# A selective scan in chunks of 127 positions instead of 122, running on across four directions; two token norms by pieces

**Trace summary.** How to read it: one execution, slowest core, us unless ns; L and a number is a source line. 1 busy time by engine, 2 the same in 40 slices (tenths; PEclk the granted TensorE clock), 3 DMA queues, 4 the chain that set the end, 5 groups by cost and what they waited for, 6 DMA issues and landing times. The chain is left out here.

```text
span 2481.5 us, 31625 instructions
## 1 busy us (share of the span) xinstructions
PE 2128.1 (86%) x8970; PEld 1307.4 (53%) x8970; DVE 2051.9 (83%) x5348; ACT 1793.3 (72%) x2412; POOL 1477.1 (60%) x1371
## 2 busy tenths in 40 slices
PE   6588888888898889889888888888887995599995
PEld 3245455455455545545545555555554552499972
DVE  7389999999999999999999999999994597633336
ACT  2298888888888888888888888888992543333346
POOL 3567887788688778879877877877876000000001
PEclk9789999999999999999999999999999997799996
DMA  2331121222122112212211221221211100003010
GB/s 67 130 68 42 36 55 40 45 46 55 36 45 52 41 36 55 56 30 51 51 35 37 59 53 24 59 50 26 41 24 53 29 1 19 19 1 79 1 50 29
DMA packets 229024, 107.02 MB, mean 43 GB/s; under 512 B 193379, under 2 KB 224923, under 8 KB 227416
## 3 DMA queue, kind: packets, MB, share of 16 engines
q1 hardware_dynamic: 228576, 104.36, 18.2%
q0 software_dynamic: 112, 0.53, 0.1%
q10 hardware_dynamic: 168, 0.12, 0.0%
HBM read 74.74 MB, written 30.21 MB: 42 GB/s over the span
## 5 line engine op out<-in xcount | busy, mean ns | idle before, releaser
L481 PE MATMUL n_ps_s<-s_u,s_tri 123*123 123x384 f32 (+1 forms) x2432 | 1071.5, 529 | 154.2 <-DVE s_u L773 151.7
L773 DVE SCALAR_TENSOR_TENSOR s_u<-s_phi,n_bc,n_ps_s 123x192 f32<-123x192 f32 x2432 | 882.6, 402 | 82.6 <-PE n_ps_s L481 82.6
L763 DVE SCALAR_TENSOR_TENSOR s_u<-s_u,n_bc,n_ps_x 122x192 f32<-122x192 f32 x2432 | 883.5, 402 | 9.0 <-ACT s_u L569 5.1
L671 POOL TENSOR_TENSOR n_half<-s_u 122x384 f32<-122x384 f32 x608 | 613.4, 1020 | 301.5 <-DVE s_u L773 295.9
L552 ACT ACTIVATE s_phi<-n_ps_z 123x512 f32<-123x512 f32 x912 | 530.2, 595 | 140.6 <-PE n_ps_z L451 136.1
L481 PEld LDWEIGHTS n_ps_s<-s_u,s_tri 123*123 123x123 f32 (+1 forms) x2432 | 378.1, 193 | 393.3 <-issue 201.4
L564 ACT ACTIVATE s_u<-s_phi,s_eps 122x1024 f32<-122x1024 f32 x456 | 522.3, 1145 | 0.0
L569 ACT ACTIVATE s_u<-s_u 122x1024 f32<-122x1024 f32 x456 | 465.5, 1057 | 0.0
L451 PEld LDWEIGHTS n_ps_z<-n_ad,n_z 96*123 96x123 bf16 x1824 | 245.2, 145 | 340.0 <-issue 169.5
L451 PE MATMUL n_ps_z<-n_ad,n_z 96*123 96x256 bf16 x1824 | 364.6, 292 | 32.3 <-ACT s_phi L552 10.4
L675 POOL TENSOR_TENSOR n_half<-n_half 122x384 f32<-122x384 f32 x304 | 319.5, 1051 | 11.9
(11 more groups left out here) (205 smaller groups left out, 2325.1 us busy)
## 6 DMA issues: line engine op xcount, KB each, us to landing
n_z<-zc_scratch SPq DMA_DIRECT2D x912, 45.8 KB, 2.6
zc_scratch<-n_parts SPq DMA_DIRECT2D x48, 366.0 KB, 3.1
n_xg<-xi_scratch SPq DMA_DIRECT2D x15, 732.0 KB, 4.5
s_tw<-in_tw SPq DMA_DIRECT2D x8, 648.0 KB, 4.7
xi_scratch<-s_phi SPq DMA_DIRECT2D x3, 1152.0 KB, 4.2
xi_scratch<-s_u SPq DMA_DIRECT2D x3, 1152.0 KB, 8.2
p_ti<-in_ti SPq DMA_DIRECT2D x8, 432.0 KB, 3.8
zc_scratch<-n_parts SPq DMA_DIRECT2D x12, 274.5 KB, 2.7
```

Of the source, the lines that this page charges most:

```text
L481: nc.tensor.matmul(ps_s[0:ROWS + 1, i % 3, 0:2 * E], s.tri[0:n, :], xs[0:n, j % B, p * 2 * E:(p + 1) * 2 * E], start=True, stop=True).then ...
L671: p_.tensor_tensor(half[:, i, :], x[:, 0:2 * E], x[:, 2 * E:4 * E], ALU.add).then_inc(halved, 1)
L763: ins = v_.scalar_tensor_tensor(by_gd(xs[0:ROWS, j % B, n * E:(n + 1) * E]), by_state(gs[0:ROWS, j % 2, :], n), scalar(j, ROWS, 0, n), by_ ...
L773: ins = v_.scalar_tensor_tensor(by_gd(xs[0:ROWS + 1, j % B, n * E:(n + 1) * E]), by_state(phi[0:ROWS + 1, j % PR, :], n), scalar(j, ROWS + ...
```

**Old kernel.**

| | us |
|---|---|
| time, median of 3 (2484.15 to 2488.64) | 2484.43 |
| the profiled execution's own time | 2484.16 |
| its span | 2481.5 |
| PE busy (matmul) | 2128.1 (86%) |
| DVE busy (VectorE) | 2051.9 (83%) |
| ACT busy (ScalarE) | 1793.3 (72%) |
| POOL busy (GpSimd) | 1477.1 (60%) |

**Task.**

```python
xs = jnp.stack([xf, xf[..., ::-1], xt, xt[..., ::-1]], axis=1)
...
dlt = jax.nn.softplus(dlt)
dA = dlt[..., None] * A_log[None, :, :, None, :]
phi = jnp.exp(-jnp.cumsum(dA, axis=3))
dbx = dlt[..., None] * jnp.swapaxes(b, 2, 3)[:, :, None] * xs[..., None]
h = phi * jnp.cumsum(dbx / (phi + 1e-12), axis=3)
y = jnp.einsum('bkdln,bknl->bkdl', h, c) + Ds[None, :, :, None]
```

**Modification.** A chunk has 127 positions. The four directions lie on one line of positions, direction k beginning at k x 2318, so that a direction begins inside the last chunk of the one before it, at row 32, 64 or 96, after a gap of 14 empty positions. That gives 73 chunks and 146 steps. In such a border chunk the decay matmul is made once for each band of rows with its direction's matrix, the triangle is replaced by a border matrix that does not carry the sum over, and the preparation, loads and additions are cut into runs of one direction. The sum over the states uses two buffers instead of four, with the same number of additions. In the token norms the mean of a piece follows its centering by four pieces; one table set is loaded ahead; the root of the spectral block's variance is computed as exp(-0.5 ln), and the weights of the next stage are prepared between the norm's pieces.

The diff, cut to its core:

```diff
-ROWS = 122
-NCH = -(-L // ROWS)
+ROWS = 127
+BEGIN = [k * ((L // ROWS) * ROWS + 32) for k in range(K)]
+NCH = -(-(BEGIN[-1] + L) // ROWS)
 GCH = 4
-GPK = -(-NCH // GCH)
 GW = GCH * ROWS
-NG = K * GPK
-KSTEPS = B * NCH
-STEPS = K * KSTEPS
+NG = -(-NCH // GCH)
+STEPS = B * NCH
+
+
+def runs(lo, hi):
+
+    spans = [(k, max(lo, BEGIN[k]), min(hi, BEGIN[k] + L)) for k in range(K)]
+    return [(k, a - BEGIN[k], e - a, a - lo) for k, a, e in spans if a < e]
+
+
+def gaps(lo, hi):
+
+    edges = [0] + [c for _, _, n, at in runs(lo, hi) for c in (at, at + n)] + [hi - lo]
+    return [(a, e - a) for a, e in zip(edges[::2], edges[1::2]) if a < e]
...
+        last_chunk = [(BEGIN[k] + L - 1) // ROWS for k in range(K)]
+        borders = last_chunk[:-1]
+
+        def bands(c):
+
+            pieces = [(k, at) for k, _, _, at in runs(c * ROWS, (c + 1) * ROWS)]
+            if len(pieces) == 1:
+                return [(pieces[0][0], 0, ROWS + 1)]
+            (k, _), (k1, r) = pieces
+            return [(k, 0, r)] + ([(k1, r, 2 * r), (k1, 2 * r, ROWS + 1)] if r == 32 else [(k1, r, ROWS + 1)])
...
                         pos = 2 * q + h
                         gd = (pos + (8 if a % B else 0)) % GD
-                        mm = nc.tensor.matmul(ps_z[0:ROWS + 1, i % 2, h * N * DE:(h + 1) * N * DE],
-                                              zt[:, a % ZR, pos, :], ad[:, a // KSTEPS % 2, gd, :],
-                                              start=True, stop=True)
+                        for k, r0, r1 in bands(chunk_of(a)):
+                            mm = nc.tensor.matmul(ps_z[r0:r1, i % 2, h * N * DE:(h + 1) * N * DE],
+                                                  zt[:, a % ZR, pos, r0:r1], ad[:, k % 2, gd, :],
+                                                  start=True, stop=True)
...
-                nc.tensor.matmul(ps_s[0:ROWS + 1, i % 3, 0:2 * E], s.tri[0:n, :],
+                tri = s.tri
+                if chunk_of(j) in borders:
+                    pe.wait_ge(border_in, 16 * (borders.index(chunk_of(j)) + 1))
+                    tri = s.border
+                nc.tensor.matmul(ps_s[0:ROWS + 1, i % 3, 0:2 * E], tri[0:n, :],
                                  xs[0:n, j % B, p * 2 * E:(p + 1) * 2 * E], start=True, stop=True).then_inc(tri_mm, 1)
 
...
             def halve(j, i):
                 if j and i == 0:
                     pool.wait_ge(quad_done, j)
+                if i >= 2:
+                    pool.wait_ge(half_step.sem, half_step.n)
                 pool.wait_ge(w_done, 8 * j + 2 * i + 2)
                 x = xs[0:ROWS, j % B, i * 4 * E:(i + 1) * 4 * E]
-                p_.tensor_tensor(half[:, i, :], x[:, 0:2 * E], x[:, 2 * E:4 * E], ALU.add).then_inc(halved, 1)
-
-            def add_halves(j, i):
-                pool.wait_ge(halved, 4 * j + i + 2)
-                half_step.inc(p_.tensor_tensor(half[:, i, :], half[:, i, :], half[:, i + 1, :], ALU.add))
+                p_.tensor_tensor(half[:, min(i, 1), :], x[:, 0:2 * E], x[:, 2 * E:4 * E], ALU.add).then_inc(halved, 1)
+
+            def add_half(j, i):
+                pool.wait_ge(halved, 4 * j + i + 1)
+                half_step.inc(p_.tensor_tensor(half[:, 0, :], half[:, 0, :], half[:, 1, :], ALU.add))
 
             def add_quads(j):
+                pool.wait_ge(halved, 4 * (j + 1))
                 pool.wait_ge(half_step.sem, half_step.n)
                 if j >= 2:
                     pool.wait_ge(y_mm, j // B)
                 lo = HALF if j % B else 0
                 two = lambda i: half[:, i, :].rearrange("p (m d) -> p m d", m=2)
-                p_.tensor_tensor(quad[:, j % B, :, lo:lo + E], two(0), two(2), ALU.add).then_inc(quad_done, 1)
+                p_.tensor_tensor(quad[:, j % B, :, lo:lo + E], two(0), two(1), ALU.add).then_inc(quad_done, 1)
...
                 if real(s_):
                     halve(s_, 0)
                     halve(s_, 1)
+                    add_half(s_, 1)
                     halve(s_, 2)
-                    add_halves(s_, 0)
+                    add_half(s_, 2)
                     halve(s_, 3)
-                    add_halves(s_, 2)
...
+    order = [("center", p) for p in range(AHEAD)]
+    for p in range(n_p):
+        order += [("mean", p)] + ([("center", p + AHEAD)] if p + AHEAD < n_p else [])
+    at = {it: i for i, it in enumerate(order)}
+
     def tensor(pe):
         pe.wait_ge(s.norm_in, 32)
-        for i in range(2 * n_p):
-            p = i % n_p
+        for i, (kind, p) in enumerate(order):
             if i >= 8:
-                pe.wait_ge(copied if i - 8 < n_p else logged, (i - 8) % n_p + 1)
-            if i >= n_p:
+                freed, q = order[i - 8]
+                pe.wait_ge(copied if freed == "center" else logged, q + 1)
+            if kind == "mean":
                 pe.wait_ge(squared, p + 1)
-            nc.tensor.matmul(ps[:, i % 8, 0:PIECE], (s.center if i < n_p else s.mean)[:, :],
-                             cut(src if i < n_p else sq, p), start=True, stop=True).then_inc(mm_done, 1)
-
-    def scalar(act):
-        for p in range(n_p):
+            nc.tensor.matmul(ps[:, i % 8, 0:PIECE], (s.center if kind == "center" else s.mean)[:, :],
+                             cut(src if kind == "center" else sq, p), start=True, stop=True
+                             ).then_inc(centered if kind == "center" else mean_done, 1)
+
+    def scalar(act, extra=None):
+        act.preload_act_table_set("natural_log_exp_and_others")
+
+        def square(p):
             act.wait_ge(copied, p + 1)
             nc.scalar.activation(cut(sq, p), cut(xc, p), ACT.Square).then_inc(squared, 1)
-        for q in range(2):
-            for p in range(q * n_p // 2, (q + 1) * n_p // 2):
-                act.wait_ge(mm_done, n_p + p + 1)
-                nc.scalar.activation(cut(rstd, p), ps[:, (n_p + p) % 8, 0:PIECE], ACT.Ln,
-                                     bias=s.eps[0:C, 0:1]).then_inc(logged, 1)
-            act.wait_ge(logged, (q + 1) * n_p // 2)
-            for r in range(2 * q, 2 * q + 2):
-                part = slice(r * T // 4, (r + 1) * T // 4)
-                nc.scalar.activation(rstd[:, part], rstd[:, part], ACT.Exp, scale=-0.5).then_inc(rstd_done, 1)
-
-    def vector(dve):
-        for p in range(n_p):
-            dve.wait_ge(mm_done, p + 1)
-            nc.vector.tensor_copy(cut(xc, p), ps[:, p % 8, 0:PIECE]).then_inc(copied, 1)
-        dve.wait_ge(copied, n_p)
-        for r in range(4):
-            part = slice(r * T // 4, (r + 1) * T // 4)
+
+        def log(p):
+            act.wait_ge(mean_done, p + 1)
+            nc.scalar.activation(cut(rstd, p), ps[:, at["mean", p] % 8, 0:PIECE], ACT.Ln,
+                                 bias=s.eps[0:C, 0:1]).then_inc(logged, 1)
+
+        def root(r):
+            act.wait_ge(logged, 2 * r + 2)
+            part = slice(2 * r * PIECE, 2 * (r + 1) * PIECE)
+            nc.scalar.activation(rstd[:, part], rstd[:, part], ACT.Exp, scale=-0.5).then_inc(rstd_done, 1)
+
+        for p in range(n_p + 3):
+            if p < n_p:
+                square(p)
+            if 2 <= p < n_p + 2:
+                log(p - 2)
+            if p >= 4 and p % 2 == 0:
+                root((p - 4) // 2)
+            if p == 7 and extra:
+                extra(act)
+
+    def vector(dve, extra=None):
+        def copy(p):
+            dve.wait_ge(centered, p + 1)
+            nc.vector.tensor_copy(cut(xc, p), ps[:, at["center", p] % 8, 0:PIECE]).then_inc(copied, 1)
+
+        def scale(r):
+            part = slice(2 * r * PIECE, 2 * (r + 1) * PIECE)
+            dve.wait_ge(copied, 2 * r + 2)
             dve.wait_ge(rstd_done, r + 1)
             nc.vector.tensor_tensor(dst[:, part], xc[:, part], rstd[:, part], ALU.mult, **rounding).then_inc(normed, 1)
-        dve.wait_ge(normed, 4)
+
+        for p in range(n_p):
+            copy(p)
+            if p >= 7 and p % 2:
+                scale((p - 7) // 2)
+        if extra:
+            extra(dve)
+        for r in range((n_p - 6) // 2, n_p // 2):
+            scale(r)
+        dve.wait_ge(normed, n_p // 2)
...
-                norm[1](act)
-                act.wait_ge(w_in, 32)
-                nc.scalar.activation(bn[:, 3, :], bn[:, 3, :], ACT.Sqrt, bias=s.eps[0:C + 1, 0:1]).then_inc(std_done, 1)
+                def root_of_variance(act):
+                    act.wait_ge(w_in, 32)
+                    nc.scalar.activation(bn[:, 3, :], bn[:, 3, :], ACT.Ln, bias=s.eps[0:C + 1, 0:1]).then_inc(std_done, 1)
+                    act.wait_ge(std_done, 1)
+                    nc.scalar.activation(bn[:, 3, :], bn[:, 3, :], ACT.Exp, scale=-0.5).then_inc(std_done, 1)
+
...
+    d["border"] = np.stack([d["tri"]] * (K - 1))
+    for a in range(K - 1):
+        r = BEGIN[a + 1] % ROWS
+        d["border"][a, :r, r:] = 0
+        d["border"][a, ROWS, r:] = 0
```

More of the change, by code:

```diff
@@ L104 @@
 PR, ZR, LEAD = 4, 3, 2
+AHEAD = 4
 def front(nc, d, s):
@@ L153, in _ @@
```

(138 more changed lines are left out.)

40 lines of the change are left out of this document (19 added, 21 removed).

**Predicted.** The prediction took the scan to be bound by the vector engine, busy 94.27 us in 100. From 2484 us it took 70 for six steps, added 10 for borders and took 19 for the norms: 2405 us, range 2390 to 2424 in 8 of 10.

**Outcome.** New time over old: 0.9772, so faster.

The changed kernel takes 2428.89 us (median of 4 runs, 2426.96 to 2432.04) against 2485.2 us: ratio 0.9772, 95% interval 0.9755 to 0.9789. That is faster by 56 us. The forecast was 2405 us, so about 24 us of the expected gain are missing. The profiled spans are 2481.5 us before and 2426.6 us after, 54.9 us apart.

What follows compares the result with a forecast made beforehand.

Steps and rivals of the forecast that it cites:

- One step lasts 11.6 us: Scan: 138 products at sixteen a step make 8.6 steps in 100 us; six fewer steps take off 70 us.
- The norms: Two token norms: 10 us less for the first, 9 us for the second with the same code.
- the 17.9 us of ScalarE's parts: First token norm: ScalarE's squares, logs and exponentials, put at some 17 us; the stage should fall from 32.5 to about 23 us.
- The borders: Three border chunks, two steps each: 96 extra decay matmuls, 19 to 28 us of tensor time, partly swallowed by slack; charged 10 us.
- 127 positions cost VectorE what 122 do: Scan products on VectorE: assumed that time goes by an instruction's 192 elements, about 404 ns each, whatever the partitions.
- GpSimd's new order costs nothing visible: GpSimd additions in the scan: order changes, number does not; busy 76.43 us in 100, so no cost expected.
- the tensor clock does not fall with fuller rows: Scan on TensorE: VectorE's share and TensorE's remaining slack were held to speak against 128 full rows slowing every step.
- The rival of a slower clock: Scan: full rows lower the tensor clock, TensorE paces steps at 12.3 us, 2508 us in all; chance of slower 0.03.

**Why the prediction was wrong in size.**

The main cause of the 56 us is that six steps of the scan are gone, each worth 10.40 us: 62.4 us. Of these 20.4 us are given back inside the scan, which ends 42.0 us earlier, and the token norms add 14.6 us. The kernel before with chunks of 120 positions in place of 122, eight steps more, took 2566.4 us against 2483.8, 82.6 us, where eight times 10.40 is 83.2. With the scan changed and the norms as before, the time was 2443.2 us, 0.983 of before (0.9813 to 0.9845). The step of the forecast that failed is that it took the mean step of 11.6 us as the price of every step that goes, 6 x 11.6 = 70 us: the steps that went were worth a steady step each, 62.4 us, and the stalls of the others did not shrink with their number but grew by 9.4, so that 53.0 us came off before the borders. Four points of the forecast of 2405 us, in the order of their size:

- **The stall in the step that prepares a group of four chunks** was not in the sum. It costs 8 to 9 us beyond a steady step in a full group, and the forecast took it for part of the mean, and so for something that falls with the number of steps. The excess over steady steps was 157.4 us before and, the borders left out, 166.8 after: 9.4 us more with one group fewer (an execution with the same scan and the norms as before had 2.3 us more still). The traces show where, 5.6 us of it in the group steps and 2.0 in the steps ahead of them, but no run tells the reasons apart: four groups of three chunks, whose steps took 16.7 to 17.4 us, gave way to full ones; a full group step lasted 19.1 us in the mean where it was 18.6; and two of the three groups whose positions belong to two directions took 21.3 us. The stall is the softplus on ScalarE with a table load on either side, a projection matmul that waits for it, the triangle behind that matmul in TensorE's order, and VectorE's running sums: with an exponential in place of the softplus, which needs no load, ten of the sixteen full group steps fell from about 19 to 16.8 or 16.9 us, in one run, and the six others took 17.7 to 20.2. The Trainium skill, ScalarE: Activation LUTs, in What ACT_TABLE_LOAD costs, gives 1283 ns for a load and 1380 ns for a drain with it. The trace agrees on the load, 1.28 us each; no drain of that length shows, the softplus ending at 496.03 us, the load beginning at 496.05 and the next exponential at its end, 497.35.
- **"One step lasts 11.6 us"** was 100 us divided by the 8.6 steps in it, group steps among them. The steady step was 10.40 us, VectorE busy throughout, with 120, 122 and 127 rows alike. So 6 x 11.6 = 70 us should have been 62.4: 7.6 us too much.
- **The norms** were to give 19 us and gave 14.6. The second, by pieces and without table loads between, went from 29.4 to 20.1 us, 9.3 us where 9 were forecast; what the pieces and what the loads gave was not separated. The first came to 27.2 us, not 23, a figure that the forecast did not work out from the 17.9 us of ScalarE's parts. ScalarE stood 3.49 us at the load of the variance, which was put between its pieces; with that moved behind nearly all pieces the norm still took 26.0 us in one run, and VectorE waited 3.85 us for the same root. What else holds the first norm above 23 us stays open.
- **The borders** were charged 10 us and cost 10.0, but not by the reason given, so the agreement is luck. The forecast priced each extra matmul alike. The border with bands of 64 and 64 rows cost nothing that shows; that of 96 and 32 rows, with as many matmuls, cost 4.5 us in three steps, and that of 32, 32 and 64 rows 5.5. With all three at 64 and 64, wrong in some rows of two borders, these steps were 10.40 us and the kernel took 2416.1 us. The Trainium skill, TensorEngine Tiling (Array Packing), says in Key Properties that different tiles can run in parallel and that changing the tiling mode drains TensorE. The trace agrees with the first: two 64-column matmuls took 0.20 us together, about what one of 128 columns takes. A pair of 96 and 32 columns took 0.47 us, but that a drain is the reason is not shown.

The misses sum up: 7.6 + 9.4 + 4.4 us, 1.0 for a scan that begins later and 1.8 elsewhere, 24.2 us, against 79 forecast and 54.9 in the spans. What was right: that 127 positions cost VectorE what 122 do (401 ns against 402), that GpSimd's new order costs nothing visible, the steady step staying at 10.40 us, and that the tensor clock does not fall with fuller rows. The rival of a slower clock, whose 12.3 us a step was worked out from no row, did not come about: the granted clock over the scan was 0.96 after and 0.95 before.

**What to carry to other kernels.**

A mean step read off a long window mixes steady steps with the steps that pay for shared preparation; before it is multiplied by a number of steps, split it into the two prices and ask which of them the change removes. Preparation that is shared by a group stays when the steps grow fewer. Where a matrix product must be cut into bands of output rows, compare the bands' shapes in a trace before their number.

**What the runs showed of the hardware that was not expected.**

- Pairs of matmuls with 64 output rows each ran in the time of one with 128 (0.41 us for four, against 0.38 us for two of 128, at a granted clock of 1.00), while bands of 96 and 32 rows in turn took 0.94 us for four.
- The load of the decay weights, in bf16, fell from a mean of 145 ns with 123 columns to 102 ns with 128, over the whole kernel. The Trainium skill, TensorE: Matmul & The Clock Gate, says in Weight-path perf modes that a fast weight load is on when the weights are 128 and their type is not FP32. The trace agrees in direction; the loads overlap the matmuls, and nothing in the time shows it.
- TensorE's granted clock fell within the group step, and its matmuls there took longer. In the step shown of the changed kernel it was 1.00 (2.4 GHz) from 487.00 to 491.90 us, the engine being busy 4.22 of these 4.90 us, and 0.50 (1.2 GHz) from 493.26 to 495.32, where the third projection took 2.06 us; with the table loads gone it took 1.11 us at 1.00. Why it fell is not shown.
